# Expert outputs combined behind the last pack, in larger groups, with one expert step ahead of the one-hots

## What was changed

The output rows of the experts are gathered and combined in units of two windows, two units in a slot, from slot 98 on; their buffers (y_got and xo) move from `work` into two places of the message ring, and the units wait for pack 92 to be used. The buffer xg grows from 16 to 24 windows with the space. There are five groups in place of six, with other lags. In slots that aren't two slots behind a last pack, VectorE's part and ScalarE's GELU of the slot's first expert step come ahead of the weighing and the one-hots of the next pack. SyncE loads W1 of a group's first two tiles ahead of its wait for the scatters.

```diff
-NREC, NLOCKB, NX, NXG, NXO, NXR, NW1 = 8, 4, 4, 16, 3, 4, 3
-GROUPS = (6, 10, 10, 9, 8, 6)
-SCATTER_LAGS = (15, 5, 5, 5, 5, 4)
-BEGIN_LAGS = (12, 7, 7, 7, 7, 6)
-FFN_RATES = (2, 2, 2, 2, 2.5, 3)
+NREC, NLOCKB, NX, NXG, NXO, NXR, NW1 = 8, 4, 4, 24, 3, 4, 3
+GROUPS = (14, 12, 9, 7, 7)
+SCATTER_LAGS = (6, 6, 6, 6, 4)
+BEGIN_LAGS = (8, 8, 8, 8, 6)
+FFN_RATES = (2, 2, 2, 2, 3)
 QUIET = 3
 COMBINE_LAG = 3
+UNIT = 2
+UNITS_BESIDE = 2
...
-    combine_at, at = [], 0
+    units = []
     for g in range(len(GROUPS)):
-        for w in range(starts[g], ends[g]):
-            at = max(at + 1, done_at[g] + COMBINE_LAG)
-            combine_at.append(at)
-    SLOTS = max(combine_at) + 1
+        whole = [(w, min(UNIT, ends[g] - w)) for w in range(starts[g], ends[g], UNIT)]
+        if ends[g] == WINDOWS and whole[-1][1] > 1:
+            whole[-1:] = [(whole[-1][0], whole[-1][1] - 1), (WINDOWS - 1, 1)]
+        units += whole
     combine_in = {}
-    for w in range(WINDOWS):
-        combine_in.setdefault(combine_at[w], []).append(w)
+    for u, (w, n) in enumerate(units):
+        at = max(PACKS, done_at[group_of[w]] + COMBINE_LAG, max(combine_in, default=0))
+        if len(combine_in.get(at, ())) == UNITS_BESIDE:
+            at += 1
+        combine_in.setdefault(at, []).append(u)
+    SLOTS = max(combine_in) + 1
...
+        COMBINE_PACK = PACKS - PERM + 1
+        o = place_of[COMBINE_PACK - 1] * PSIZE
...
+        y_got = ring[:, o:o + NXO * UNIT * 2 * D].rearrange("p (s a k d) -> p s a k d", s=NXO, a=UNIT, k=2)
+        o += NXO * UNIT * 2 * D
+        xo = ring[:, o:o + NXO * UNIT * D].rearrange("p (s a d) -> p s a d", s=NXO, a=UNIT)
...
+        def head(i):
+
+            return 0 if i - 2 in last_pack else 1
...
+                def gather_outputs(u):
+                    first, n = units[u]
+                    g_ = group_of[first]
+                    if u == 0:
+                        pool.wait_ge(messages_up, UN * (COMBINE_PACK + 1))
+                    if first == starts[g_]:
                         done = first_tile[g_] + tiles_of[g_]
                         pool.wait_ge(y_out[0], 16 * ((done + 1) // 2))
                         pool.wait_ge(y_out[1], 16 * (done // 2))
+                    if u >= NXO:
+                        pool.wait_ge(combined, u - NXO + 1)
+                    for a in range(n):
+                        w = first + a
+                        for k in range(2):
+                            g.indirect_dma_start(y_got[0:rows_of(w), u % NXO, a, k, :], None, ys_dram[g_],
...
                 def begin(g):
+                    load_w1(g, 0)
+                    load_w1(g, 1)
                     sp.wait_ge(sent[g % 2], sent_by(g))
                     for j in range(3):
                         load_rows(g, j)
-                    load_w1(g, 0)
-                    load_w1(g, 1)
...
+                def load_x2(u):
+                    first, n = units[u]
+                    if u == 0:
+                        sp.wait_ge(messages_up, UN * (COMBINE_PACK + 1))
+                    for w in range(first, first + n):
+                        sp.wait_ge(x2_out[w % NX], 16 * (w // NX + 1))
+                    if u >= NXO:
+                        sp.wait_ge(out_out[u % NXO], 16 * (u // NXO))
+                    sp.dma_start(xo[:, u % NXO, 0:n, :],
...
+                def store_out(u):
+                    first, n = units[u]
+                    sp.wait_ge(combined, u + 1)
...
# ScalarE, slot i
+                    for g, j in steps.get(i, ())[:head(i)]:
+                        if 1 <= j <= tiles_of[g]:
+                            gelu(g, j - 1)
                     if i + 1 < PACKS:
                         weigh(i + 1)
...
-                    for g, j in steps.get(i, ()):
+                    for g, j in steps.get(i, ())[head(i):]:
                         if 1 <= j <= tiles_of[g]:
                             gelu(g, j - 1)
...
# VectorE
+                def combine(u):
+                    first, n = units[u]
+                    dve.wait_ge(xo_in[u % NXO], 16 * (u // NXO + 1))
+                    dve.wait_ge(y_got_in[u % NXO], outputs_by[u])
+                    for k in range(2):
+                        for a in range(n):
...
                 for i in range(SLOTS):
                     ahead = i + 1 < PACKS
+                    for g, j in steps.get(i, ())[:head(i)]:
+                        keep_and_finish(g, j)
                     if ahead:
                         coefs(i + 1)
...
-                    for w in combine_in.get(i, ()):
-                        combine(w)
+                    for u in combine_in.get(i, ()):
+                        combine(u)
```

More of the change, by code:

```diff
@@ L105, in gnn_moe_kernel @@
         done_at.append(slot - 1)
-    combine_at, at = [], 0
+    units = []
     for g in range(len(GROUPS)):
-        for w in range(starts[g], ends[g]):
-            at = max(at + 1, done_at[g] + COMBINE_LAG)
-            combine_at.append(at)
-    SLOTS = max(combine_at) + 1
+        whole = [(w, min(UNIT, ends[g] - w)) for w in range(starts[g], ends[g], UNIT)]
+        if ends[g] == WINDOWS and whole[-1][1] > 1:
+            whole[-1:] = [(whole[-1][0], whole[-1][1] - 1), (WINDOWS - 1, 1)]
+        units += whole
     combine_in = {}
-    for w in range(WINDOWS):
-        combine_in.setdefault(combine_at[w], []).append(w)
+    for u, (w, n) in enumerate(units):
[4 more added lines that the diff above has]
+    SLOTS = max(combine_in) + 1
+    outputs_by = [sum(2 * 16 * n for _, n in units[u % NXO:u + 1:NXO]) for u in range(len(units))]
     scatter_in = {last_pack[g] + SCATTER_LAGS[g]: g for g in range(len(GROUPS))}
@@ L187, in gnn_moe_kernel @@
             before_in.append(earlier[-1] if earlier else None)
+        COMBINE_PACK = PACKS - PERM + 1
+        o = place_of[COMBINE_PACK - 1] * PSIZE
+        assert place_of[COMBINE_PACK] == place_of[COMBINE_PACK - 1] + 1 and NXO * UNIT * 3 * D <= 2 * PSIZE
+        y_got = ring[:, o:o + NXO * UNIT * 2 * D].rearrange("p (s a k d) -> p s a k d", s=NXO, a=UNIT, k=2)
+        o += NXO * UNIT * 2 * D
+        xo = ring[:, o:o + NXO * UNIT * D].rearrange("p (s a d) -> p s a d", s=NXO, a=UNIT)
         w2_sb = big[:, 0:EXPERTS * HC * D]
@@ L219, in gnn_moe_kernel @@
         o += NXG * D
[L220 to L223, removed]
         hidT = work[:, o:o + 2 * H].rearrange("p (s k n) -> p s k n", s=2, k=HC)
@@ L467, in scatter @@
                                                  xg[0:rows, w % NXG, :], None).then_inc(sent[g_ % 2], 16)
-                def gather_outputs(w):
-                    g_ = group_of[w]
-                    if w == starts[g_]:
+                def gather_outputs(u):
[4 more added lines that the diff above has]
+                    if first == starts[g_]:
                         done = first_tile[g_] + tiles_of[g_]
@@ L474, in gather_outputs @@
                         pool.wait_ge(y_out[1], 16 * (done // 2))
[L475 to L481, removed]
+                    if u >= NXO:
[4 more added lines that the diff above has]
+                            g.indirect_dma_start(y_got[0:rows_of(w), u % NXO, a, k, :], None, ys_dram[g_],
+                                                 bass.IndirectOffsetOnAxis(ap=pos_i[0:rows_of(w), k, w:w + 1], axis=0)
+                                                 ).then_inc(y_got_in[u % NXO], 16)
                 for s in range(2):
@@ L503, in _ @@
                         scatter(scatter_in[i])
-                    for w in combine_in.get(i, ()):
-                        gather_outputs(w)
+                    for u in combine_in.get(i, ()):
+                        gather_outputs(u)
             @block.sync
@@ L654, in load_spilled @@
                                  ).then_inc(reloaded[n], 16)
[L656 to L660, removed]
+                def load_x2(u):
[7 more added lines that the diff above has]
+                    sp.dma_start(xo[:, u % NXO, 0:n, :],
+                                 x2_dram[first * P:(first + n) * P, :].rearrange("(a p) d -> p a d", p=P)
+                                 ).then_inc(xo_in[u % NXO], 16)
+                def store_out(u):
+                    first, n = units[u]
+                    sp.wait_ge(combined, u + 1)
+                    if first == WINDOWS - 1:
+                        sp.dma_start(out[first * P:N, :], xo[0:TAIL, u % NXO, 0, :]).then_inc(out_out[u % NXO], 16)
+                    else:
+                        sp.dma_start(out[first * P:(first + n) * P, :].rearrange("(a p) d -> p a d", p=P),
+                                     xo[:, u % NXO, 0:n, :]).then_inc(out_out[u % NXO], 16)
                 for i in range(SLOTS):
@@ L677, in _ @@
                                          ).then_inc(x2_out[(w - 1) % NX], 16)
-                    for w in combine_in.get(i, ()):
-                        if w == 0:
+                    for u in combine_in.get(i, ()):
+                        if u == 0:
                             load_x2(0)
```

(22 more changed lines are left out.)

## The program it belongs to

```python
# x: 6250 rows of 256; E = 106250 edges, sorted by dst
h = layernorm(x) @ W_eff.T                       # W with small entries pruned
msg = edge_weight[:, None] * h[src]              # small messages are zeroed, but for locked nodes and loops
x = x + segment_sum(msg, dst) + b
xn = layernorm(x) * gamma + beta
top_vals, top_idx = top_k(xn @ Wr + br, 2)       # 8 experts, 2 for each row
w = softmax(top_vals)
y = 0
for e in range(8):
    y_e = gelu(xn @ W1[e] + b1[e]) @ W2[e] + b2[e]    # 256 -> 512 -> 256
    y = y + y_e * w_full[..., e, None]
x = x + y
```

## Where the time went without the edit

| what | value |
|---|---|
| median of 3 runs | 1688.59 us (1688.46 to 1691.41) |
| the profiled execution: time, span | 1690.58 us, 1688.8 us |
| granted TensorE clock, mean | 0.852 |
| TensorE busy | 1267.3 us (75%) |
| GpSimd busy | 1100.9 us (65%) |
| VectorE busy | 939.3 us (56%) |
| ScalarE busy | 728.3 us (43%) |
| GpSimd message gathers (L431, ring) | 801, 976 ns each |
| GpSimd scatters (L465) | 98, 996 ns each |
| GpSimd gathers of expert outputs (L479) | 98, 970 ns each |
| chain that ended last, by engine | TensorE 32%, GpSimd 22%, VectorE 18%, issue 12%, ScalarE 10%, DMA 4% |

### One profiled run, no edit

The page is one execution under the profiler, slowest core; times in us unless marked ns, Lnnn a source line. Parts: engine busy times, 40 slices in busy tenths (PEclk is TensorE's granted clock), DMA queues, the critical chain, the costliest instruction groups (busy, mean ns, idle before and its releaser), DMA issues.

```text
span 1688.8 us, 25309 instructions
## 1 busy us (share of the span) xinstructions
PE 1267.3 (75%) x6960; PEld 1089.2 (64%) x6960; DVE 939.3 (56%) x3001; ACT 728.3 (43%) x1924; POOL 1100.9 (65%) x1123
## 2 busy tenths in 40 slices
PE   5797776776669973699983598986588885789892
PEld 2576665665558862588872477875477774678792
DVE  7779997676635562455553455554455554454233
ACT  5640002554546551366552355653355553542230
POOL 5227787776777637777767777776777777733113
PEclk9985556788889976899996599998699988898996
DMA  9355984449478614788753688863688855766574
GB/s 326 132 150 171 362 276 129 128 126 325 125 233 250 205 65 118 231 256 248 241 147 125 180 254 255 242 205 124 179 250 255 249 169 151 238 205 198 183 246 124
DMA packets 213013, 340.86 MB, mean 202 GB/s; under 512 B 37852, under 2 KB 140707, under 8 KB 211467
## 3 DMA queue, kind: packets, MB, share of 16 engines
q1 hardware_dynamic: 152715, 189.64, 33.9%
q0 software_dynamic: 52608, 142.00, 30.0%
q10 hardware_dynamic: 7552, 7.60, 1.5%
HBM read 263.69 MB, written 81.83 MB: 205 GB/s over the span
## 4 chain that ended last, share of the span: by engine, by line
PE 32%; POOL 22%; DVE 18%; issue 12%; ACT 10%; DMA 4%; ACTq 1%; DVEq 0%; SPq 0%; POOLq 0%
POOL ring L431 14%; PE ps L841 9%; PE ps L779 9%; PE ps L828 8%; ACT keep L931 6%; POOL slot_inputs L465 5%; DVE work L1163 4%; DVE work L1159 3%; PE ps L733 3%; DMA ring<-h_rows,recs 2%; POOL work L479 2%; ACT L956 2%; DVE work L1156 1%; POOL keep L421 1%; ACT work L956 1%
## 5 line engine op out<-in xcount | busy, mean ns | idle before, releaser
L431 POOL DMA_INDIRECT ring<-h_rows,recs x801 | 781.8, 976 | 249.3 <-issue 236.4
L931 ACT ACTIVATE keep<-lockb,coef 128x128 f32<-128x128 f32 x882 | 349.9, 480 | 313.0 <-DVE coef L1224 312.9
L779 PE MATMUL ps<-ring,S 128*128 128x256 f32 x1674 | 425.5, 413 | 24.5 <-DVE S L1231 24.5
L779 PEld LDWEIGHTS ps<-ring,S 128*128 128x128 f32 x1674 | 345.1, 209 | 83.0 <-DVE S L1231 28.1
L1231 DVE SCALAR_TENSOR_TENSOR S<-iota_row,coef,keep 128x128 f32<-128x128 f32 x882 | 293.3, 351 | 86.0 <-ACT keep L931 58.5
L828 PE MATMUL ps<-work,big 128*128 128x128 f32 x2240 | 288.4, 285 | 6.7 <-DMA big<-in_L_ffn_W_dram 5.7
L841 PE MATMUL ps<-big,work 128*128 x1120 | 270.9, 385 | 25.0 <-ACT work L956 23.4
L828 PEld LDWEIGHTS ps<-work,big 128*128 128x128 f32 x2240 | 276.5, 201 | 7.9 <-DMA big<-in_L_ffn_W_dram 6.3
L841 PEld LDWEIGHTS ps<-big,work 128*128 128x128 f32 x1120 | 204.6, 193 | 52.9 <-issue 30.4
L956 ACT ACTIVATE work<-ps,param_cols 128x128 f32<-128x128 f32 x560 | 158.0, 370 | 167.4 <-PE ps L828 166.0
L1333 DVE TENSOR_TENSOR work<-ps,b_b 128x256 f32<-128x256 f32 x140 | 59.4, 424 | 304.7 <-PE ps L841 299.2
(11 more groups left out here) (208 smaller groups left out, 1109.4 us busy)
## 6 DMA issues: line engine op xcount, KB each, us to landing
big<-in_L_ffn_W_dram SPq DMA_DIRECT2D x140, 512.0 KB, 4.8
big<-slot_inputs SPq DMA_DIRECT2D x140, 128.0 KB
slot_outputs<-work SPq DMA_DIRECT2D x140, 128.0 KB
ring<-h_rows,recs POOLq DMA_INDIRECT x801
slot_inputs<-zeros SPq DMA_DIRECT2D x2, 3456.0 KB, 29.0
h_rows<-ring SPq DMA_DIRECT2D x7, 899.5 KB, 5.2
xw<-x_rows SPq DMA_DIRECT2D x49, 128.0 KB
x_rows<-xw SPq DMA_DIRECT2D x49, 128.0 KB, 4.2
```

The source lines that it names most:

```text
L431: g.indirect_dma_start(places[q][:, u, :], None, h_dram, bass.IndirectOffsetOnAxis(ap=idx[:, half * UN + u, 0:1], axis=0)).then_inc(gather ...
L779: pe.matmul(ps[:, w % 2, 0:D], S[:, t % NS, :], places[place_of[i]][:, u, 0:D], start=(c == 0), stop=(c == COLS - 1)).then_inc(messages_up, 1)
L931: act.activation(keep[:, i % 2, u, :], lockb[:, w % NLOCKB, :], ACT.Identity, scale=coef[:, i % 2, 5, u:u + 1], bias=coef[:, i % 2, 4, u:u ...
```

## Measured

The kernel now needs 0.62% more time.

The changed kernel took 1699.99 us (median of 4 runs, 1698.65 to 1702.73), the kernel before 1689.89 us beside it: a ratio of 1.0062, 95% interval 1.0043 to 1.0080. The forecast was 1637 us.

A forecast was written before the change was run, and what follows sets the result against it. The prediction took GpSimd's issues, 1.25 us apart, to bound the pack stage. From 1688.6 us it took 80 for 64 issues fewer and 5 for one boundary less, and added 33 behind the last pack: 1637 us, between 1600 and 1678.

The forecast's parts named there:

- The step that failed: Expert slots of the pack stage: first GELU ahead of the weighing cuts a TensorE wait, so most of 80 us is kept.
- GpSimd is the engine that never rests: Pack stage: GpSimd issues start 1.25 us apart; 64 fewer ahead of the last pack save 80 us, most of it kept.
- Some 5 us for one boundary less: Pack stage: one group boundary less gains some 5 us more.
- 33 us more behind the last pack: Last pack to end: 97 us of GpSimd issues, 86 us of steps, 30 us of outputs: 213 us instead of 180.
- the strongest way to slower: Tail units wait in turn for gather, store, next load, adding 90 us; body keeps half its gain: about 1715 us; slower 0.10.

## Afterwards

### Why the prediction was wrong

The forecast was 1637 us, between 1600 and 1678: up to the end of the last pack's messages (the pack stage) 80 us gained by taking 64 gathers off GpSimd and 5 us by one group boundary less, behind it 33 us lost, and for the new order inside a slot no term but one wait of TensorE less. Measured were 1700.0 us against 1689.9 us.

**The step that failed.** It is the one on the order inside the slot, which was forecast to help. It cost 53.6 us.

**The main cause.** The change was slower because VectorE and ScalarE now do one expert step ahead of the next pack's coefficients and one-hots. Taken out of the changed kernel, that order alone brought it from 1700.0 to 1648.0 us, 2.5% faster than before; put alone into the kernel before, it made that 1.5% slower. In spans, taken in this order, the 11.9 us are: combining moved behind the last pack +1.7, larger groups -43.4, the step ahead +53.6. (The first of these holds also the buffers in the ring and W1 loaded ahead of a wait, which weren't tried apart. The parts act on one another: in the kernel before, the step ahead cost 30.0 us of span.)

**How the order costs time.** I had argued that the first GELU ahead of the weighing cuts a wait of TensorE. It does: TensorE no longer waits for ScalarE's GELU. But two other things move back in its place. The timeline of after, in an even slot (start us, us, engine, line, operation, tiles):

```profile
1002.23 1.89 PE L873 MATMUL ps<-big,work 128*128 x8
...
1004.26 0.42 DVE L1368 TENSOR_TENSOR work<-ps,b_b 128x256 f32<-128x256 f32 x1 [2.89 <-PE ps L873]
1004.61 0.16 DVE L1254 TENSOR_SCALAR coef<-recs 128x9 f32<-128x9 f32 x1
...
1005.77 3.57 ACT L963 ACTIVATE keep<-lockb,coef 128x128 f32<-128x128 f32 x9 [0.82 <-DVE coef L1259]
...
1009.25 0.35 ACT L979 COPY xT<-ps 128x256 f32<-128x256 f32 x1
...
1009.65 0.61 PE L829 MATMUL ps<-Wr_scaled,xT 128*128 128x8 f32 x4 [1.79 <-ACT xT L979]
...
1010.11 2.19 PE L811 MATMUL ps<-ring,S 128*128 128x256 f32 x9
```

Read it downwards: VectorE stands 2.89 us waiting for the second layer of the step it has taken on first (L873), and only then makes the coefficients of the next pack (L1254 on). ScalarE's nine weighings (L963) follow those, its copy of the turned window (L979) follows them, and TensorE, which needs that copy for the router (L829) ahead of the next messages (L811), stands idle for 1.79 us. In the odd slot the one-hots are later too, and with them the window's sum and its normalising, for which the next turning (L819) waits. TensorE's waits in six pairs of slots of the changed kernel (670 to 835 us; us in total, times, longest):

```profile
PE ps L829 <- ACT xT L979: 10.9, 6, 1.9
...
PE ps L819 <- ACT work L972: 10.0, 6, 1.7
```

and in six pairs without the step ahead, the rest of the change in place (664 to 819 us):

```profile
PE ps L873 <- ACT work L988: 5.6, 6, 1.0
...
PE ps L819 <- ACT work L972: 5.5, 6, 0.9
```

These four lines are all of TensorE's idle time there: 20.9 of 21.0 us, and 11.1 of 11.1. The wait for the GELU (L988), 0.9 us a pair, is gone; a wait of 1.8 us for the copy has come, and the wait for the normalising has grown by 0.75. That is 0.82 us for a slot; the schedule has 56 slots with both a pack and steps, so 46 us of the 54.6 us by which the pack stage got longer. The ends of the packs, compared one by one, put nearly all of the other 9 us where a group's expert steps begin or end; the waits there weren't traced.

VectorE worked through its queue in order, so that what stood behind the wait was late. The Trainium skill states that order in "PSUM — Partial Sum Buffer", section "Engine vs sequencer instructions": "ScalarE/VectorE/GpSimdE queues are strict FIFO." The trace agrees: the coefficients need nothing of the step, and yet came only behind its wait of 2.89 us.

**"GpSimd is the engine that never rests", so 64 issues of 1.25 us are worth 80 us.** The 1.25 us hold. The 80 us do not: the kernel before without these gathers and additions ended its last pack only 44.0 us earlier. My own rows had the reason: a slot with steps takes 12.9 us, and with a window combined beside it GpSimd needs 13.75, so the slot can gain 0.85 us and not 2.50. By the schedule 25 of the 32 windows are combined in such slots; 25 x 0.85 + 7 x 2.50 make 39 us, by estimate. GpSimd filled every microsecond from 722 to 856 us, the stretch that I had read, but it waited elsewhere in the pack stage. Its idle time there that ended with VectorE's routing, ahead of its scatters, is this in the kernel before:

```profile
POOL slot_inputs L465 <- DVEq L1301: 37.3, 2, 33.0
```

and this with the early gathers and additions alone left out of it:

```profile
POOL slot_inputs L466 <- DVEq L1302: 60.0, 4, 34.3
```

So the time no longer spent on the combining partly became such waits, as the loop of an expert slot took over as the bound. In the changed kernel they come to 55.0 us:

```profile
POOL slot_inputs L480 <- DVEq L1336: 55.0, 3, 25.3
```

**Some 5 us for one boundary less.** This term was mis-sized ten times over: without the step ahead, the changed kernel ended its last pack 52.9 us earlier with the new groups than with the old. Every group rounds its experts' rows up to whole tiles, so five groups need 133 tiles where six need 140, and by the schedule all seven fall away ahead of the last pack; seven steps at 3.73 us make 26 us by estimate, and TensorE was busy for 27.8 us less. I counted the steps behind the last pack (34 in both) and not those ahead of it. The other 25.1 us were idle time of TensorE. In the same two kernels GpSimd's waits for the routing, with the old groups and then with the new, were:

```profile
POOL slot_inputs L480 <- DVEq L1336: 67.8, 4, 30.4
```

```profile
POOL slot_inputs L480 <- DVEq L1336: 13.1, 2, 12.3
```

Four of the old groups' scatters came five slots behind their last pack, the new ones, but for the last, come six slots behind; that fits the shorter waits. The lags and the boundary less weren't tried apart.

**33 us more behind the last pack.** It was 56.0 us. With the gathers and additions of the first 35 windows left out of the changed kernel 29.6 us went, which is near the 33 us that I had put on GpSimd's gathers and scatters there. With these windows' loads and stores left out as well another 24.4 us went, and 2.0 us remain. I had named that in the strongest way to slower (each unit waits for its gather, its store and the next load), but not in the sum. (The 1715 us given for that way don't follow from its own terms: the forecast with 90 us more behind the last pack and half of the 80 us not gained is 1767 us.) SyncE waits for these in program order, ahead of the expert rows and W1. SyncE's own waits in after, from 1468 to 1600 us:

```profile
SPq L693 <- DVE ring L1386: 53.0, 17, 10.7
SPq L682 <- DMA out_dram<-ring: 17.9, 11, 5.2
```

L693 waits in store_out for a unit's additions, L682 in load_x2 for an earlier store to land. In the chain that ended last the consequence is one piece, the rows of the first tiles of the last group, issued late, while TensorE stood idle for 24 us (first the chain, then TensorE's timeline):

```profile
1572.88 2.83 DMA out_dram<-ring
1577.72 6.73 DMA big<-slot_inputs
1586.77 3.01 PE ps L860 x16
```

```profile
1584.50 0.69 PE L850 MATMUL ps<-ident,big 128*128 128x128 f32 x2 [24.09 <-DMA big<-slot_inputs]
```

How much of the 24.4 us is SyncE's waiting and how much the traffic itself of these loads and stores wasn't tried apart.

The Trainium skill says of the DMA engines in "DMA: Bandwidth & Descriptors", section "Anatomy of one DMA — SWDGE (gpsimd) path", which is about DMAs that GpSimd issues: any semaphore wait happens on the issuing sequencer before dispatch, not in the DMA engines. The trace agrees for SyncE, with the 53.0 and 17.9 us that its queue waited.

**The sum.** Without the step ahead the same change took 1648 us, inside my range; but that was luck, three errors that nearly cancel: the gain from the combining was too high by 34 us, that from the groups too low by 48, and the cost behind the last pack too low by 24. On the order inside the slot, the step that failed, a gain was claimed from removing one wait, without asking what would be queued behind the work that was brought forward.

### What to carry to other kernels

When work is brought forward in an in-order queue, list what then stands behind its wait, and follow each to the engine that sets the pace; a wait removed there says little until the waits that come in its place are counted. An engine that is full in one stretch needn't set the pace of the whole stage: leave its work out in one run, and see how much of that time comes back (44 of 80 us here). Before moving work from a loop to the end of a kernel, ask whether the end has room on every engine in its path, the one that issues loads and stores among them: here 45.8 us gained in the loop came back as 47.5 us behind it.

### What the runs showed of the hardware that was not expected

GpSimd's indirect gathers of 128 rows, back to back, start 1.25 us apart, mostly 0.95 us busy and 0.30 us in which the profile shows no work, whether a row has 257 numbers (of h) or 256 (of the experts' outputs); 36 early ones were busy for 1.22 us. ScalarE loads its function table anew for the GELU in about every second expert slot, 31 times at 1283 ns, in the kernel before, in the kernel after and without the step ahead alike:

```profile
1002.50 1.28 ACT L988 ACT_TABLE_LOAD   x1 [2.61 <-PE ps L860]
```

In the kernel before and without the step ahead that load lies in the chain that ended last, between the copy of the turned window and the GELU; it wasn't tried apart.
